# A four-layer graph network on 8 cores: the second layer multiplies by the laplacian before the weights, with merged loads and new instruction orders

### Which function is being tuned?

```python
def _layernorm(x, axis=-1, eps=1e-05):
    m = jnp.mean(x, axis=axis, keepdims=True)
    v = jnp.var(x, axis=axis, keepdims=True)
    return (x - m) / jnp.sqrt(v + eps)

def _L1_gnn_ref(X, A, W, b):
    A_hat = A + jnp.eye(A.shape[-1], dtype=A.dtype)
    d_inv_sqrt = A_hat.sum(axis=-1) ** (-0.5)
    L = A_hat * d_inv_sqrt[:, :, None] * d_inv_sqrt[:, None, :]
    x = X @ W + b
    return jnp.einsum('bij,bjf->bif', L, x)

h = jnp.maximum(_layernorm(x, axis=-1), 0.0)
x = x + _L0_gnn_ref(h, adj, ...)   # 8 heads, tanh(adj * scores), relu
h = jnp.maximum(_layernorm(x, axis=-1), 0.0)
x = x + _L1_gnn_ref(h, adj, L1_gnn_W, L1_gnn_b)
h = jnp.maximum(_layernorm(x, axis=-1), 0.0)
x = x + _L2_gnn_ref(h, adj, ...)   # masked softmax attention, elu
h = jnp.maximum(_layernorm(x, axis=-1), 0.0)
x = x + _L3_gnn_ref(h, adj, ...)   # three graph convolutions
```

### What does the change do?

- Second layer: DVE scales the centred x by 1/std and takes the relu (`scaled_relu`); PE multiplies this, as it stands, by `lapT`, which gives the transposed product (`laplacian`); ACT writes the hi half of it, DVE the lo half; PE multiplies by the weights; DVE scales and adds to the residual as before. The transposes of this layer and the step `gcn_out` are gone.
- The bias b becomes rowsum(L) b: PE multiplies `lapT` by ones (`laplacian_sums`), DVE scales the sums, POOL multiplies the bias by them (`laplacian_bias`) and adds the product to the residual (`residual0_bias`).
- eps sits in a 257th column of the centred x, so the squares of ACT include it, and a POOL instruction of each 1/std is gone in layers two and three.
- 13 products of zeros at the start instead of 11, and 6 more behind `project_first` of the second graph.
- `adj` and its transpose come in one load per stream, each bias with its weights; the host lays out x and adj by stream.
- The orders of all steps on all engines are new.

```diff
-    WARM_UPS = 11
+    WARM_UPS = 13
+    FILLERS = 6
...
+            nc.gpsimd.memset(xn_all[:, :, :, D:D + 1], D * math.sqrt(D * EPS))
...
                 def step(q):
                     s, g = divmod(q, PAIR)
-                    inv_std = rstd[s][:, g:g + 1]
                     pool.wait_ge(s_square[l], nth(f"square{l}", q))
-                    nc.gpsimd.tensor_scalar(inv_std, squares[s][:, g:g + 1], float(D), EPS * D * D, ALU.mult,
-                                            ALU.add).then_inc(s_veps[l], 1)
-                    pool.wait_ge(s_veps[l], nth(f"scale{l}", q))
-                    nc.gpsimd.tensor_tensor(inv_std, inv_std, minus_half[:, 0:1], ALU.pow).then_inc(s_rstd[l], 1)
+                    nc.gpsimd.tensor_tensor(rstd[s][:, g:g + 1], squares[s][:, g:g + 1], minus_half[:, 0:1],
+                                            ALU.pow).then_inc(s_rstd[l], 1)
...
+            def laplacian_bias(q):
+                s, g = divmod(q, PAIR)
+                if nth("rb", q) == 1:
+                    pool.wait_ge(s_w_gcn, 16)
+                pool.wait_ge(s_sums, nth("rsum_out", s))
+                nc.gpsimd.tensor_scalar(lap_bias[s][:, g, :], bg_sb, lap_sums[s][:, g:g + 1], None,
+                                        ALU.mult).then_inc(s_lap_bias, 1)
+
+            def residual0_bias(q):
+                s, g = divmod(q, PAIR)
+                pool.wait_ge(s_norm[1], nth("normalise1", q))
+                pool.wait_ge(s_lap_bias, nth("rb", q))
+                nc.gpsimd.tensor_tensor(x_res[s][:, g, :], x_res[s][:, g, :], lap_bias[s][:, g, :],
+                                        ALU.add).then_inc(s_biased, 1)
...
+            def laplacian_out(q):
+                act.wait_ge(s_lap_ps, nth("lh", q))
+                nc.scalar.activation(chunks_of(hT_r[q // PAIR][0], q), bank_chunks(q),
+                                     ACT.Identity).then_inc(s_lap_hi, 1)
...
-            def gcn_out(q):
-                s, g = divmod(q, PAIR)
-                if nth("gcn_out", q) == 1:
-                    dve.wait_ge(s_b_gcn, 16)
+            def scaled_relu(q):
+                s, g = divmod(q, PAIR)
                 dve.wait_ge(s_rstd[1], nth("scale1", q))
+                nc.vector.tensor_scalar(xn[s][:, g, 0:D], xn[s][:, g, 0:D], rstd[s][:, g:g + 1], 0.0, ALU.mult,
+                                        ALU.max).then_inc(s_scaled, 1)
+
+            def laplacian_sums_out(s):
+                dve.wait_ge(s_sums_ps, nth("rsum", s))
+                nc.vector.tensor_tensor(lap_sums[s][:], bank[s][:, D:D + 2 * PAIR:2], dinv[s][:], ALU.mult).then_inc(s_sums, 1)
+
+            def laplacian_lo(q):
+                hi, lo = (chunks_of(t, q) for t in hT_r[q // PAIR])
+                dve.wait_ge(s_lap_hi, nth("lh_out", q))
+                nc.vector.tensor_tensor(lo, bank_chunks(q), hi.bitcast(f32), ALU.subtract).then_inc(s_lap_lo, 1)
+
+            def residual1(q):
+                s, g = divmod(q, PAIR)
+                dve.wait_ge(s_biased, nth("bias1", q))
                 dve.wait_ge(s_gcn_ps, nth("gcn", q))
-                nc.vector.scalar_tensor_tensor(out=u[s][:, part(g, D)], in0=bank_of(q)[:, 0:D], scalar=rstd[s][:, g:g + 1],
-                                               in1=bg_sb[:], op0=ALU.mult, op1=ALU.add).then_inc(s_gcn, 1)
-
-            def residual1(q):
-                s, g = divmod(q, PAIR)
-                dve.wait_ge(s_lap_ps, nth("laplacian", q))
                 nc.vector.scalar_tensor_tensor(out=x_res[s][:, g, :], in0=bank_of(q)[:, 0:D],
...
                 last.then_inc(s_proj_first, 1)
+                if g == PAIR - 1:
+                    for _ in range(FILLERS):
+                        mm(score_ps[:, 0, 0:P], zeros[:], zeros[:])
...
+            def laplacian_sums(s):
+                pe.wait_ge(s_res0, pair_of("residual0", s))
+                pe.wait_ge(s_lapT, nth("lap_c", s))
+                for g in range(PAIR):
+                    last = mm(bank[s][:, D + 2 * g:D + 2 * (g + 1)], lapT[s][:, part(g, N)], ones[:])
+                last.then_inc(s_sums_ps, 1)
+
+            def laplacian(q):
+                s, g = divmod(q, PAIR)
+                if g == 0:
+                    pe.wait_ge(s_sums, nth("rsum_out", s))
+                else:
+                    pe.wait_ge(s_masked[0], nth("mask_scores0", LAST))
+                    pe.wait_ge(s_masked[1], nth("mask_scores1", LAST))
+                pe.wait_ge(s_lapT, nth("lap_c", s))
+                pe.wait_ge(s_scaled, nth("norm1b", q))
+                for f in range(KC):
+                    last = mm(bank_of(q)[:, part(f, N)], xn[s][:, g, part(f, P)], lapT[s][:, part(g, N)])
+                last.then_inc(s_lap_ps, 1)
+
             def gcn(q):
                 pe.wait_ge(s_w_lo["gcn"], 1)
-                pe.wait_ge(s_hT_lo[1], nth("relu1_lo", q))
+                pe.wait_ge(s_lap_lo, nth("lh_lo", q))
                 by_nodes(bank_of(q)[:, 0:D], q, Wg_r, hT_r[q // PAIR]).then_inc(s_gcn_ps, 1)
-
-            def laplacian(q):
-                s, g = divmod(q, PAIR)
-                pe.wait_ge(s_lapT, nth("lap_c", s))
-                pe.wait_ge(s_gcn, nth("gcn_out", q))
-                mm(bank_of(q)[:, 0:D], lapT[s][:, part(g, N)], u[s][:, part(g, D)]).then_inc(s_lap_ps, 1)
```

The loads, cut:

```diff
-                sp.dma_start(adj_in[s][:], pair(adj, s)).then_inc(s_adj[s], 16)
-            def load_adjT(s):
-                sp.dma_start(adjT[s][:], pair(adj_t, s)).then_inc(s_adjT[s], 16)
+                sp.dma_start(adj_in[s][:], adj[s]).then_inc(s_adj[s], 16)
...
-                sp.dma_start(Wg_sb[:], w_gcn).then_inc(s_w_gcn, 16)
-                sp.dma_start(bg_sb[:], b_gcn).then_inc(s_b_gcn, 16)
+                sp.dma_start(gcn_in[:], gcn).then_inc(s_w_gcn, 16)
```

More of the change, by code:

```diff
@@ L36 @@
[L36 to L47, removed]
@@ L57 @@
[L57 to L64, removed]
@@ L73 @@
[L73 to L80, removed]
@@ L99 @@
[L99 to L103, removed]
+    heads_hi=(0,),
+    relu0g=(1, 2),
+    project_out=(3, 7, 13, 18),
+    relu0=(None, 4, 6, 10),
+    transform_out=(5, 11, 19, 25),
+    nodes_out=(8, 16, 29, 33),
+    gcn_hi=(9,),
@@ new lines @@
+    tanh0=(12, 23, 28, 35),
+    conv1_w_hi=(14,),
+    tanh1=(15, 22, 30, 36),
+    conv3_w_hi=(17,),
+    conv2_w_hi=(20,),
+    attend_out=(21, 27, 34, 41),
+    att_hi=(24,),
+    square1=(32, 26, 39, 31, 44, 42, 45, 59),
+    lh_out=(37, 38, 48, 40, 51, 47, 53, 71),
+    square2=(43, 49, 68, 56, 63, 60, 69, 92),
+    relu2=(46, 50, 73, 55, 75, 62, 67, 91),
+    wh_out=(52, 57, 79, 65, 90, 78, 74, 98),
+    z_out=(54, 61, 84, 70, 93, 81, 77, 103),
+    exp=(58, 64, 87, 76, 96, 95, 82, 107),
@@ new lines @@
+    elu_exp=(66, 72, 94, 83, 102, 100, 88, 112),
+    normalise3=(80, 85, 104, 99, 114, 110, 101, 120),
+    ah_out=(86, 89, 109, 108, 115, 113, 123, 124),
+    conv1_out=(97, 116, 118, 128),
+    support2_out=(106, 105, 121, 122, 126, 127, 132, 131),
+    conv2_out=(111, 125, 130, 133),
+    support3_out=(117, 119, 129, 134, 136, 135, 137, 138),
+    stats0=(0, 2, 7, 8, 12, 11, 21, 18),
+    variance0=(1, 3, 9, 10, 13, 14, 24, 22),
+    heads_lo=(4,),
+    normalise0=(5, 6, 16, 15, 19, 17, 29, 27),
@@ new lines @@
+    relu0_lo=(None, 20, 26, 35),
+    degrees=(23, 36, 30, 38),
+    adj_mask=(28, 34, 25, 31),
+    mask_scores0=(32, 39, 41, 52),
+    mask_scores1=(33, 37, 45, 54),
+    att_cols=(40,),
+    residual0=(44, 42, 49, 48, 57, 58, 69, 71),
+    normalise1=(50, 43, 60, 51, 59, 63, 72, 83),
+    rsum_out=(46, 53, 67, 79),
+    norm1b=(55, 47, 65, 56, 74, 70, 80, 100),
+    lh_lo=(61, 62, 89, 64, 84, 77, 86, 111),
+    residual1=(66, 73, 96, 78, 90, 85, 94, 117),
+    normalise2=(68, 75, 99, 81, 93, 87, 97, 118),
@@ new lines @@
+    relu2_lo=(76, 82, 108, 91, 114, 104, 102, 131),
+    logits=(88, 95, 122, 106, 133, 119, 116, 146),
+    reciprocal=(92, 98, 125, 112, 137, 135, 120, 150),
+    elu_relu=(101, 107, 134, 121, 148, 143, 127, 157),
+    residual2=(103, 110, 136, 123, 149, 144, 130, 159),
+    stats3=(105, 113, 138, 124, 151, 145, 132, 161),
+    variance3=(109, 115, 140, 129, 153, 147, 139, 163),
+    ah_lo=(126, 128, 154, 152, 160, 158, 169, 170),
+    conv1_hi=(141, 162, 165, None),
+    conv1_lo=(142, 164, 166, None),
@@ new lines @@
+    conv2_hi=(155, 171, 174, None),
+    conv2_lo=(156, 172, 175, None),
+    residual3=(167, 168, 173, 178, 177, 176, 179, 180),
+    scale0=(0, 1),
+    scale0p=(None, 2, 3, 5),
+    lap_b=(4, 8, 11, 15),
+    lap_a=(6, 17, 9, 14),
+    lap_c=(7, 18, 12, 16),
+    gcn_lo=(10,),
+    conv1_w_lo=(13,),
+    conv3_w_lo=(19,),
+    scale1=(24, 20, 31, 26, 36, 33, 38, 48),
+    att_lo=(21,),
+    rb=(29, 22, 28, 25, 35, 34, 43, 42),
+    conv2_w_lo=(23,),
+    bias1=(30, 27, 46, 32, 39, 41, 44, 49),
@@ new lines @@
+    scale2=(37, 40, 53, 45, 59, 51, 52, 62),
+    normalise_probs=(47, 50, 60, 56, 64, 63, 58, 68),
+    bias_less_one=(54,),
+    scale3=(55, 57, 66, 61, 69, 67, 65, 75),
+    residual2_bias=(74, 76, 71, 72, 73, 77, 70, 78),
```

(130 more changed lines are left out.)

136 lines of the change are left out of this document (36 added, 100 removed).

### Where does the old version spend its time?

How to read it: one execution, slowest core, us unless ns; L and a number is a source line. 1 busy time by engine, 2 the same in 40 slices (tenths; PEclk the granted TensorE clock), 3 DMA queues, 4 the chain that set the end, 5 groups by cost and what they waited for, 6 DMA issues and landing times.

```text
span 92.9 us, 2259 instructions; the slowest of 8 cores (89.9 to 92.9 us)
## 1 busy us (share of the span) xinstructions
PE 86.9 (94%) x778; PEld 77.6 (84%) x778; DVE 68.5 (74%) x208; ACT 65.2 (70%) x177; POOL 50.8 (55%) x122
## 2 busy tenths in 40 slices
PE   5968989999999999989999999998999999999970
PEld 5946979997978889658998988888999899999850
DVE  0068929994999999999997999999999650531260
ACT  5105055479999999977699999979877486845410
POOL 3043602409992189998887778986818978000000
PEclk9999999999999999999999999999999999999998
DMA  0798999910000000000000000000000030000135
GB/s 4 221 263 251 292 240 264 303 33 0 0 7 4 0 11 0 0 4 0 0 7 0 0 0 0 0 4 7 0 0 0 0 113 11 0 0 0 64 105 169
DMA packets 6155, 5.52 MB, mean 59 GB/s; under 512 B 640, under 2 KB 5376, under 8 KB 6144
## 3 DMA queue, kind: packets, MB, share of 16 engines
q1 hardware_dynamic: 6000, 5.12, 19.1%
q10 hardware_dynamic: 144, 0.26, 1.0%
HBM read 4.33 MB, written 1.05 MB: 58 GB/s over the span
## 4 chain that ended last, share of the span: by engine, by line
PE 56%; DVE 22%; issue 5%; POOL 5%; DMA 5%; ACT 4%; DVEq 0%; POOLq 0%; ACTq 0%
PE bank L755 30%; PE score_ps L755 21%; DVE scores_sb L658 5%; DMA x_in<-x 5%; DVE xn L629 3%; DVE x_res L668 2%; DVE a_products L589 2%; DVE u L678 2%; DVE x_res L684 1%; DVE hT_r_lo L643 1%; DVE x_out L737 1%; POOL rstd L365 1%; ACT wh L520 1%; PE score_ps L813 1%; PE bank L813 1%
## 5 line engine op out<-in xcount | busy, mean ns | idle before, releaser
L658 DVE TENSOR_TENSOR scores_sb<-score_ps,adjT 128x1024 f32<-128x1024 f32 x8 | 9.5, 1216 | 1.4 <-PE score_ps L755 1.4
L382 POOL TENSOR_TENSOR rstd<-rstd,minus_half 128x1 f32<-128x1 f32 x16 | 9.0, 563 | 1.3
L509 ACT ACTIVATE scores_sb<-scores_sb 128x1024 f32<-128x1024 f32 x8 | 8.5, 1075 | 0.0
L475 ACT ACTIVATE squared<-xn 128x256 f32<-128x256 f32 x16 | 6.9, 431 | 1.1 <-DVE xn L629 1.0
L629 DVE TENSOR_SCALAR xn<-x_res,sums 128x256 f32<-128x256 f32 x16 | 7.0, 446 | 0.1
L596 DVE BATCH_NORM_STATS2 stats<-x_in 128x6 f32<-128x256 f32 x8 | 3.1, 413 | 5.3 <-DMA x_in<-x 5.3
L493 ACT ACTIVATE uT<-bank,columns_sb 128x256 f32<-128x256 f32 x8 | 3.4, 474 | 5.0 <-PE bank L755 5.0
L434 POOL TENSOR_TENSOR x_res<-x_res,b_sb 128x256 f32<-128x256 f32 x8 | 5.7, 734 | 0.8 <-ACT xn L482 0.8
L482 ACT ACTIVATE xn<-x_res,shift,rstd 128x256 f32<-128x256 f32 x8 | 4.8, 603 | 1.7 <-POOL shift L396 1.7
L755 PE MATMUL score_ps<-zeros 128*128 128x128 f32 x22 | 5.1, 428 | 1.0 <-POOL zeros L341 1.0
L379 POOL TENSOR_SCALAR rstd<-squares 128x1 f32<-128x1 f32 x16 | 3.4, 212 | 4.7 <-ACT squared L475 3.4
(11 more groups left out here) (183 smaller groups left out, 340.5 us busy)
## 6 DMA issues: line engine op xcount, KB each, us to landing
out_x<-x_out SPq DMA_DIRECT2D x8, 128.0 KB, 1.7
x_in<-x SPq DMA_DIRECT2D x3, 256.0 KB, 5.4
W_sb<-w_conv SPq DMA_DIRECT2D x3, 256.0 KB, 6.6
adjT<-adj_t SPq DMA_DIRECT2D x4, 128.0 KB, 6.0
adj_in<-adj SPq DMA_DIRECT2D x4, 128.0 KB, 5.5
Wp_sb<-w_heads ACTq DMA_DIRECT2D x1, 256.0 KB, 4.4
x_in<-x SPq DMA_DIRECT2D x2, 128.0 KB, 4.5
Wg_sb<-w_gcn SPq DMA_DIRECT2D x1, 256.0 KB, 5.2
```

The lines of the kernel that those rows point to most:

```text
L382: nc.gpsimd.tensor_tensor(inv_std, inv_std, minus_half[:, 0:1], ALU.pow).then_inc(s_rstd[l], 1)
L475: nc.scalar.activation(squared[s][:, g, :], xn[s][:, g, :], ACT.Square, scale=1.0 / D, accum_out=squares[s][:, g:g + 1]).then_inc(s_square ...
L509: nc.scalar.activation(t, t, ACT.Tanh).then_inc(s_tanh[i], 1)
L658: nc.vector.tensor_tensor(scores_sb[s % SCORE_BUFFERS][:, part(i, HALF), :].rearrange("p r (c n) -> p (r c) n", n=PN), score_ps[:, part(i, ...
```

### What were the times without the change?

| what | before |
|---|---|
| median of 3 runs (range) | 93.63 us (93.57 to 95.09) |
| the profiled execution, its time | 94.69 us |
| its span on the slowest core (fastest core) | 92.9 us (89.9) |
| PE busy | 86.9 us (94%) |
| PE weight loads busy | 77.6 us (84%) |
| DVE busy | 68.5 us (74%) |
| ACT busy | 65.2 us (70%) |
| POOL busy | 50.8 us (55%) |
| chain that ended last, shares | PE 56%, DVE 22%, issue 5%, POOL 5%, DMA 5%, ACT 4% |

### What happened to the run time?

Run time went up by 6.2%.

The change made the kernel slower. Measured beside the kernel before, it took 100.62 us in the median of 4 executions (98.98 to 103.08) against 94.09 us (93.57 to 95.09); the ratio is 1.062, with a 95% interval of 1.038 to 1.085.

A forecast was written before the change was run, and what follows sets the result against it. Bound by PE and short hand-overs until 23 us, DVE until 41 us, then almost wholly PE until 89 us. Sum: 93.6 - 0.8 (PE) - 0.7 (start) = 92.1 us, between 90.0 and 94.6.

The forecast's parts named there:

- the one on POOL: POOL loses 3.4 us, gets 16 passes over 256 elements, 11 us; net 8 us, counted as no time.
- The early idle time: On POOL: its laplacian work moves into early idle time, a reason to count no time for the net 8 us.
- The strongest way to the other side: Second layer: square, power, scale (about 1.4 us) in series behind POOL 80% busy; to 96 us, chance of slower 0.09.
- PE was to save 0.8 us: PE: fewer transposes save 1.8 us, products with ones give back about 1 us, leaving 0.8 us.
- The start was to give 0.7 us: Start on PE: longer zero products bring the upper clock earlier, up to 1.7 us; fillers cost 0.7 to 1.3; 0.7 gained.
- DVE was to come out even: DVE: scale and relu (0.446 us) replaces the step into u (0.475 us); with the sums' small products, no gain.

### Why was the prediction wrong?

**Main cause.** The forecast was 92.1 us, 1.5 us faster than the kernel before; the kernel took 100.6 us, against 94.1 us measured beside it. The main cause is the bias of the second layer as work for POOL: 16 passes over 256 elements, 13.7 us busy, in a stretch where POOL's results are waited for. With these passes alone taken out (and so without the second layer's bias), the changed kernel took 96.5 us, and its ratio to the kernel before fell from 1.062 to 1.023: 3.8 of the 6.2 points lost. Put alone into the kernel before, at places of their own in POOL's order, they made it 12.7% slower (105.7 us).

**The step that failed** was the one on POOL: 8 us net on "an engine that is busy 55%", for which I "count no time". (It came to 11.8 us net, 50.8 to 62.6 us, as the multiply took 966 ns where I had priced both passes at up to 730.) 55% is the mean of the whole span. In the 20 us from 34 to 54 us POOL was busy for 17.0 us already, and its share in the slices of the page said so. The early idle time did take in the laplacian and weight work as I assumed (without the bias passes POOL is busy only 9.5 of those 20 us), but in this kernel the bias passes wait for the first layer's residuals and must end before those of the second. So they all ran between 31.8 and 53.9 us on the profiled core, and 12.8 of the 18.4 us that POOL is now busy between 34 and 54 us are theirs.

**How it came to cost time**, in three ways that the traces show. POOL works in order, and the power for 1/std stood behind bias passes of 0.97 us; the chain of waits ran over POOL for 17% of the span, against 4% without these passes. 1/std had moved from beside the product to ahead of it, so such a delay could reach PE, which was busy 16.7 us of the 20 instead of 19.6. And DVE's passes that only read and write SBUF got slower under POOL's additions: 24 centring and scaling passes took 13.0 us with the bias passes and 9.8 us without, although their own work is the same. The shares of the three were not separated, and whether the same passes would cost less at other places in POOL's order, behind each power, was not tried.

**The strongest way to the other side** was named, square, power and scale in series behind a POOL that is 80% busy, at 96 us and with a chance of 0.09. It was near the right mechanism, too small and far too unlikely, and it missed that the bias passes would fill POOL there: without them the same series in the same order took the second layer through faster than before (20.0 us from last mask to last residual, against 22.5). The prediction had both figures: the 80% stood in the same text as the "55%", and only the 80% fits the stretch.

**The terms of the sum.** PE was to save 0.8 us: 1.8 us by fewer products, 1 us given back. The products with ones took 2.2 us busy, and each stream's four instructions held PE for 0.36 us (from 40.87 to 41.23 us), 1.4 us in all, so about 0.4 us was left; but PE's busy time does not show it: 86.2 us, against 85.9 us in the kernel before with the same added zero products. It did not matter, as PE was no longer what the stretch waited for. The start was to give 0.7 us: the added zero products alone, in the kernel before, gave 0.4% (93.6 against 93.95 us). They made all 8 cores of that profiled execution start at the upper clock level, but the cores that had already done so end about 0.8 us later. DVE was to come out even: its busy time rose from 68.5 to 73.0 us, of which 2.8 us went away with the bias passes. The rest, 1.7 us net, goes with passes that other POOL work covers in the new orders, with the bias passes or without: the first layer's mask over `adj` went from 281 to 482 ns, the subtraction of halves in the last layer from 690 to 857 ns.

**What stays open** is the rest, 2.3%, with an interval of 1.3 to 3.4% (96.5 us without the bias passes). By the marks of all cores it lies ahead of the last mask on DVE (34.6 against 32.9 us) and in the third layer (15.1 us from the end of the second, against 13.4), while the new second layer itself, without the bias passes, goes from last mask to last residual in 20.0 us instead of 22.5. The third layer's instructions are nearly those of before, which speaks for the new orders; that was not shown. Two parts can be told apart. Against the kernel before with the same added zero products, both with every core at the upper level in the profiled execution, the last output comes 1.3 us later (90.2 against 88.9 us). The rest shows in single cores: in four of the six executions without the bias passes one or more cores had a mean granted clock of about 0.98, and the slowest core took 94.6 to 95.0 us, against 93.3 us in the profiled one. In the kernel before with the zero products that happened in one execution of ten. When the clock fell in those executions is not recorded. Two passes over weights on POOL, which stretch the centrings at 28 to 34 us, explain part of the late mask: moved away, the mask ended 1.6 us sooner, but the kernel gained only 0.6 us at its end (99.6 us), and nothing when the bias passes were gone too (96.8 us). The orders of before, put on the new second layer, gave 104.1 us and so did not tell orders from structure.

### What carries over to other kernels?

Moving work to the engine that is "55% busy" is judged in the stretch where the work must run, between the result it needs and the result that needs it, and not by the mean of the span. Before a product is turned round so that a scalar chain (square, power, scale) stands ahead of it instead of beside it, look at what else the engine of that chain has in its order there: every pass ahead of the power can then be in the critical path, as bias passes were here at 35.8 and 42.8 us. If a term can join an instruction that exists, as the bias did in DVE's step into `u`, it needs no pass of its own; as passes of its own on GpSimd it cost about 3.6 us here.

### What did the runs show of the hardware?

Some of GpSimd's passes slow VectorE's passes over SBUF, and by more than a fair share. The scale of 128 x 256 takes 0.35 us at its quickest, but 1.12 us where a 1.28 us subtraction of two tensors on POOL lay over it, and it ended 0.16 us behind that pass; at half its speed it would have ended after 0.70 us. It depends on what POOL does. Under POOL's addition the scale took 0.82 us, under POOL's scalar multiply 0.35 (the changed kernel, start us, us):

```profile
41.34 0.73 POOL L437 TENSOR_TENSOR x_res<-x_res,lap_bias 128x256 f32<-128x256 f32 x1
41.40 0.82 DVE L700 TENSOR_SCALAR xn<-xn,rstd 128x256 f32<-128x256 f32 x1
...
42.79 1.98 POOL L429 TENSOR_SCALAR lap_bias<-gcn_in,lap_sums 128x256 f32<-128x256 f32 x2 [0.17 <-DVE lap_sums L706]
43.27 0.35 DVE L700 TENSOR_SCALAR xn<-xn,rstd 128x256 f32<-128x256 f32 x1
```

Under the multiplies no core's scale took more than 0.42 us. POOL's power over one column, 0.59 us each, did not slow it either (0.35 us at 45.34 us, among three of them from 44.74 to 46.36 us). Residual additions that read one operand from PSUM stayed at 0.41 us throughout (409 to 417 ns in the changed kernel, 406 to 423 before). The Trainium skill, GPSIMD Engine Reference, 1. Specifications, says that GpSimd's SBUF interfaces are shared with VectorE and names DVE instructions in a 2-port mode or with two SBUF inputs as those that meet contention. For two SBUF inputs this trace agrees: the subtraction of the last layer's halves took 0.69 us alone and 1.25 us where POOL's bias additions of that layer lay over it, without the second layer's bias passes too. Whether the scale, which has one SBUF tensor as input, runs in a 2-port mode no trace here shows.

GpSimd's scalar multiply into a separate tile took 966 ns for 256 elements, longer than its addition of two tensors of the same size (751 ns).

A product with only two columns is not cheap on PE: float32 128 x 128 weights against 2 columns held it for 0.09 us per instruction, against 0.11 us with 128 columns at the upper level.

The clock of PE after a start of zero products differs from core to core in one execution. With 11 of them, four of eight cores ran the first projection at or near the pace of the lower level, 1.2 GHz (3.0 to 3.7 us), and on one of these the granted clock read 1.00 all the same. With 13, one of the 48 cores in the six profiled kernels that have them did (3.47 us, behind 1.5 us without work), and the others took 1.95 to 2.02 us, even one whose PE had then stood idle for 2.37 us. In the middle of the changed kernel the clock fell on four of eight cores; here core 1 after its wait of 1.8 us for ACT (window, busy us of PE, weight loads, DVE, ACT, POOL, then granted clock, DMA share, GB/s):

```profile
34.00:36.00 2.00, 0.73 (x4) 0.73 (x5) 1.97 (x4) 2.00 (x5) 1.67 (x3) 0.80 0.03 8
36.00:38.00 2.00, 2.00 (x11) 2.00 (x10) 1.57 (x6) 1.11 (x2) 2.00 (x3) 0.50 0.00 0
38.00:40.00 2.00, 2.00 (x38) 1.67 (x38) 2.00 (x6) 1.44 (x6) 1.85 (x4) 0.84 0.00 0
```

Core 0 had the same wait and kept 1.00, and its products there took the upper level's time. It cost core 1 nothing: from its last mask to its last output it took 58.4 us, as core 0 did.
